# The second attention rewritten: context transposed by head, keys and values for their own heads only, plain fp32 products, division after the values

## The chip, the cores and the metric

The kernel runs on one core of a Trainium2 chip. The metric is the device time of one execution in microseconds, the median of the timed runs.

## The reference

Four layers follow one another on x (32 batches x 112 rows x 256); only the third is touched. It is an attention of 16 heads of 16 numbers in which head h sees only the context rows h, h + 16, h + 32 and so on: 23 of the 375 rows.

```python
def _L1_xattn_ref(hidden_states, key_value_states, Wq, bq, Wk, bk, Wv, bv, Wo, bo, stride):   # stride 16
    ...
    m = Tk // stride
    idx = jnp.arange(H)[:, None] + stride * jnp.arange(m)[None, :]
    Kg = jnp.take_along_axis(K, idx[None, :, :, None], axis=2)
    Vg = jnp.take_along_axis(V, idx[None, :, :, None], axis=2)
    scores = jnp.einsum('bhqd,bhkd->bhqk', Q, Kg) * scaling
    attn = jax.nn.softmax(scores, axis=-1)
    out = jnp.einsum('bhqk,bhkd->bhqd', attn, Vg)
    return out.transpose(0, 2, 1, 3).reshape(B, Tq, E) @ Wo.T + bo

x = x + jnp.tanh(g_xattn[0]) * _L0_xattn_ref(ctx_1024, _layernorm(x), ...)
x = x + jnp.tanh(g_ffn[0]) * _L0_ffn_ref(_layernorm(x), ...)
x = x + jnp.tanh(g_xattn[1]) * _L1_xattn_ref(_layernorm(x), ctx_1024, ..., 16)
x = x + jnp.tanh(g_ffn[1]) * _L1_ffn_ref(_layernorm(x), ...)
```

## The kernel before

The four layers are four blocks, each finished before the next begins. The second attention, `strided_attention`, goes through the 32 batches in a pipeline: in one step PE, ScalarE, VectorE and POOL work on batch s (scores and exponentials), t = s - 1 (values and output), f = s + 1 (context, keys, queries, values) and g = s + 2 (gathers). The eight expert rows of every token of the layer before are gathered here by POOL's indirect DMAs and added to x, with weights, by VectorE. The context is loaded by rows and transposed by PE; keys are projected for all 368 rows and masked, so that one product of 256 by 368 gives the scores of all heads; values likewise. Every product runs three times on fp32r parts (high times high, high times low, low times high), and ScalarE makes the high part and VectorE or POOL the low part of each operand. All engines take their instructions in the written order, and semaphores between them set the order around the change.

Of the kernel before, what the change touches and what calls it, by code (L numbers as in the profile page):

```python
# [4 lines left out]
F32 = mybir.dt.float32  # L5
# [1262 lines left out]
def pipeline_ahead(eng, nb, step):  # L1268

    step(None, None, None, Batch(0, 0))  # L1270
    for s in range(-1, 2):
        step(*(Batch(0, s + k) if s + k >= 0 else None for k in (0, -1, 1, 2)))
    with eng.Fori(0, (nb - 4) // 2) as i:
        for off in (2, 3):
            step(Batch(i, off), Batch(i, off - 1), Batch(i, off + 1), Batch(i, off + 2))
    for s in range(nb - 2, nb + 1):
        step(*(Batch(0, s + k) if s + k < nb else None for k in (0, -1, 1, 2)))


def strided_attention(nc, x, ys, slots, weights, ctx, gate_in, WqT, WkT, WvT, WoT, biasT, bo, row_mask, col_mask, x_out):  # L1280

    NB, Q, D = x.shape
    H = 16
    DH = D // H  # L1290
    TOP = slots.shape[2]
    PER = ctx.shape[1] // H
    KEYS = PER * H
    CC = D // 128
    chunks = [(k, min(128, KEYS - k)) for k in range(0, KEYS, 128)]
    KC = len(chunks)
    SCALE = float(DH) ** -0.5
    C_T, Z_Q, K_0, S_B, P_OUT, O_B = 0, 2, 3, 5, 6, 7

    with ExitStack() as st:  # L1300
        def sb(name, shape, dt=F32):
            return st.enter_context(nc.sbuf_tensor(name, shape, dt))
# [12 lines left out]
        gate = sb("c_gate", [Q, 1])
        rmask = sb("c_row_mask", [128, D])
        cmask = sb("c_col_mask", [128, CC, KEYS])
        ident = sb("c_ident", [128, 128])
        half = sb("c_half", [Q, 1])
        rows = [sb(f"c_rows{p}", [128, KC, D]) for p in range(2)]  # L1320
        x_in = [sb(f"c_x_in{p}", [Q, D]) for p in range(2)]
        x_res = [sb(f"c_x_res{p}", [Q, D]) for p in range(2)]
# [6 lines left out]
        rstd = sb("c_rstd", [Q, 1])  # L1329
        z = sb("c_z", [Q, D])  # L1330
        cT = split_sb("c_cT", [128, CC, KEYS])
        zT = split_sb("c_zT", [128, CC * Q])
        k32 = sb("c_k32", [128, CC, KEYS])
        kT = split_sb("c_kT", [128, CC, KEYS])
        qT = split_sb("c_qT", [128, CC * Q])
        v32 = sb("c_v32", [128, KC, D])
        v = [split_sb(f"c_v{p}", [128, KC, D]) for p in range(2)]
        peak = sb("c_peak", [Q, H])
        e32 = sb("c_e32", [Q, KEYS])
        total = sb("c_total", [Q, H])  # L1340
        inv = sb("c_inv", [Q, H])
        prob = sb("c_prob", [Q, KC * 128])
        pT = split_sb("c_pT", [128, KC * Q])
        oT = split_sb("c_oT", [128, CC * Q])
        ps = st.enter_context(nc.psum_tensor("c_ps", [128, 8, 512], F32))

        w_in, small_in, ident_ok, gate_ok, w_hi_ok, w_lo_ok, bo_ok = (
            sem(n) for n in ("c_w_in", "c_small_in", "c_ident_ok", "c_gate_ok", "c_w_hi_ok", "c_w_lo_ok", "c_bo_ok"))
        rows_in, x_in_in, slot_in, weight_in, stored = (
            [sem(f"c_{n}{p}") for p in range(2)] for n in ("rows_in", "x_in_in", "slot_in", "weight_in", "stored"))  # L1350
        arrived = [[sem(f"c_arrived{p}_{k}") for k in range(TOP)] for p in range(2)]
        added = sem("c_added")

        stats_done, mv_done, eps_done, rstd_done, z_done = (sem("c_" + n) for n in ("stats_done", "mv_done", "eps_done", "rstd_done", "z_done"))
        cT_mm, cT_hi_done, cT_done = (sem("c_" + n) for n in ("cT_mm", "cT_hi_done", "cT_done"))
        zT_mm, zT_hi_done, zT_done = (sem("c_" + n) for n in ("zT_mm", "zT_hi_done", "zT_done"))
        k_mm, k32_done, k_hi_done, k_done = (sem("c_" + n) for n in ("k_mm", "k32_done", "k_hi_done", "k_done"))
        q_mm, q_hi_done, q_done = (sem("c_" + n) for n in ("q_mm", "q_hi_done", "q_done"))
        v_mm, v32_done, v_hi_done, v_done = (sem("c_" + n) for n in ("v_mm", "v32_done", "v_hi_done", "v_done"))
        s_mm, peak_done, e32_done, exp_done, total_done, inv_done, prob_done = (  # L1360
            sem("c_" + n) for n in ("s_mm", "peak_done", "e32_done", "exp_done", "total_done", "inv_done", "prob_done"))
        pT_mm, pT_hi_done, pT_done = (sem("c_" + n) for n in ("pT_mm", "pT_hi_done", "pT_done"))
        o_mm, o_hi_done, o_done = (sem("c_" + n) for n in ("o_mm", "o_hi_done", "o_done"))
        out_mm, xb_done, out_done = (sem("c_" + n) for n in ("out_mm", "xb_done", "out_done"))
        pool_passed, dve_passed = sem("c_pool_passed"), sem("c_dve_passed")
        block = st.enter_context(nc.Block())

        def at(b):
            return bass.ds(b.count(1), 1)

        def heads(ap):

            return ap.rearrange("q (m h) -> q h m", h=H)

        @block.sync
        def _(sp):
            for n, m in enumerate((WqT, WkT, WvT, WoT)):
                sp.dma_start(raw[:, n, :], m.rearrange("p c o -> p (c o)")).then_inc(w_in, 16)

            def step(s, t, f, g):  # L1380
                if g is not None:
                    p = g.parity
                    if not g.first(2):
                        sp.wait_ge(cT_mm, g.count(1, -1))
                    whole = KEYS // 128
                    sp.dma_start(rows[p][:, 0:whole, :], ctx[at(g), 0:whole * 128, :].rearrange("a (k p) d -> p (a k) d", p=128)
                                 ).then_inc(rows_in[p], 16)
                    sp.dma_start(rows[p][0:KEYS - whole * 128, whole, :], ctx[at(g), whole * 128:KEYS, :].rearrange("a p d -> p (a d)")
                                 ).then_inc(rows_in[p], 16)
                    for dst, src, done in ((slot_now, slots, slot_in), (weight_now, weights, weight_in), (x_in, x, x_in_in)):  # L1390
                        if dst is slot_now and not g.first(2):
                            sp.wait_ge(added, g.count(TOP, -TOP))
                        if dst is x_in and not g.first(2):
                            sp.wait_ge(xb_done, g.count(1, -1))
                        sp.dma_start(dst[p][:, :], src[at(g), :, :].rearrange("a q d -> q (a d)")).then_inc(done[p], 16)

            pipeline_ahead(sp, NB, step)

        @block.gpsimd
        def _(pool):  # L1400
            make_identity(nc, pool, ident, ident_ok)
            nc.gpsimd.memset(half[:, :], -0.5).then_inc(ident_ok, 1)
            pool.wait_ge(gate_ok, 1)
            nc.gpsimd.tensor_scalar(bo_row[:, :], bo_row[:, :], gate[:, 0:1], None, MUL).then_inc(bo_ok, 1)
            pool.wait_ge(bo_ok, 1)
            pool.wait_ge(ident_ok, 3)

            def low(dst, src, ready, b, done):
                pool.wait_ge(ready, b.count(1, 1))
                nc.gpsimd.tensor_tensor(dst[1], src, dst[0].bitcast(F32), SUB).then_inc(done, 1)  # L1410

            def gather(g, start, stop):

# [872 lines left out]
```

## Time and profile before

| | before |
|---|---|
| median of 3 runs (lowest to highest) | 3177.77 us (3173.99 to 3182.73) |
| the profiled execution: its time, its span | 3176.41 us, 3174.7 us |
| PE, PEld busy | 2532.7 us (80%), 2312.7 us (73%) |
| DVE (VectorE) busy | 2058.1 us (65%) |
| ACT (ScalarE) busy | 1205.5 us (38%) |
| POOL (GpSimd) busy | 1588.5 us (50%) |
| first and last output addition of the second attention | 2289.3 us and 2807.7 us |

Busy shares are over the whole span, and so over four layers with different limits; what a change in one layer is worth is read from that layer's stretch alone. PEld is the loading of weights into TensorE, which overlaps PE.

### The profile page before, as it was taken

How to read it: one execution, taken by the hardware profiler on the slowest of the kernel's cores; microseconds unless marked ns; L12 is line 12 of the kernel's file. 1: busy time of each engine (PE TensorE's matmuls, PEld its weight loads, DVE VectorE, ACT ScalarE, POOL GpSimd, SP SyncE). 2: the span in 40 equal slices, each digit the busy share in tenths (PEclk: the TensorE clock that was granted, in tenths of full speed). 3: DMA queues.
4: the chain of work that ended last, by engine and by line, in shares of the span. 5: the costliest groups of instructions: out<-in, count | busy, mean ns of one | idle time of the engine just before them, and what ended most of it. 6: DMA issues, size and time to landing. Idle time of an engine off the chain costs nothing. (4 is left out here: it accounts for less than half of the span.)

```text
span 3174.7 us, 53907 instructions
## 1 busy us (share of the span) xinstructions
PE 2532.7 (80%) x16526; PEld 2312.7 (73%) x16526; DVE 2058.1 (65%) x4489; ACT 1205.5 (38%) x2556; POOL 1588.5 (50%) x1479
## 2 busy tenths in 40 slices
PE   4899999999999997095008989998577777758999
PEld 4799999999999895084008888887577666737887
DVE  3677777777777765868105555555688888864555
ACT  2344444444444442031006666665222222222332
POOL 1323232323232321078777888887677777723333
PEclk8899999999999998598559999999688989879999
DMA  2211211121112111032359999998333333310001
GB/s 76 76 57 56 75 57 60 59 73 55 58 55 78 55 46 51 14 121 93 108 155 286 297 292 300 300 295 265 104 92 90 86 90 86 87 53 26 15 10 47
DMA packets 272125, 341.04 MB, mean 107 GB/s; under 512 B 42187, under 2 KB 226966, under 8 KB 272054
## 3 DMA queue, kind: packets, MB, share of 16 engines
q1 hardware_dynamic: 239042, 272.81, 27.7%
q0 software_dynamic: 23040, 58.75, 6.0%
q10 hardware_dynamic: 9972, 8.58, 0.9%
q8 instruction: 38, 0.62, 0.1%
q14 instruction: 33, 0.27, 0.0%
HBM read 199.72 MB, written 136.55 MB: 106 GB/s over the span
## 5 line engine op out<-in xcount | busy, mean ns | idle before, releaser
L1798 POOL TENSOR_TENSOR r_w_lo<-r_w_raw,r_w_hi 128x768 fp32r<-128x768 f32 x176 | 325.2, 1848 | 106.5 <-ACT r_w_hi L1817 105.2
L477 ACT ACTIVATE probs<-score_ps,nmax 128x487 f32<-128x487 f32 x224 | 149.8, 669 | 513.5 <-DVE nmax L582 513.5
L1835 DVE TENSOR_TENSOR r_xT_lo<-r_turn_ps,r_xT_hi 128x512 fp32r<-128x512 f32 x176 | 121.7, 692 | 323.2 <-ACT r_xT_hi L1812 323.2
L2157 POOL DMA_INDIRECT slots_in<-g_z_now,g_slot_now x224 | 242.0, 1080 | 156.8 <-DMA g_slot_now<-g_slot 88.8
L1417 POOL DMA_INDIRECT c_got<-slots_out,c_slot x256 | 253.2, 989 | 65.3 <-issue 60.8
L1857 PE MATMUL r_turn_ps<-g_ident,r_rows 128*128 128x128 f32 x704 | 107.2, 275 | 198.5 <-DMA r_rows<-slots_in 198.4
L1817 ACT ACTIVATE r_w_hi<-r_w_raw 128x768 fp32r<-128x768 f32 x176 | 148.6, 845 | 297.2 <-DMA r_w_raw<-in_L_ffn_packed 296.4
L1857 PEld LDWEIGHTS r_turn_ps<-g_ident,r_rows 128*128 128x128 f32 x704 | 82.0, 142 | 199.6 <-DMA r_rows<-slots_in 199.5
L595 DVE TENSOR_TENSOR pT_lo<-turn_ps,pT_hi 125x512 fp32r<-125x512 f32 x224 | 152.8, 682 | 77.1 <-ACT pT_hi L470 77.1
L74 PE MATMUL r_up_ps<-r_xT_hi,r_w_hi 128*128 128x256 f32 x704 | 200.3, 285 | 1.1 <-POOL r_w_lo L1798 1.1
L76 PE MATMUL r_up_ps<-r_xT_hi,r_w_lo 128*128 128x256 f32 x704 | 200.1, 284 | 0.0
L75 PE MATMUL r_up_ps<-r_xT_lo,r_w_hi 128*128 128x256 f32 x704 | 200.0, 284 | 0.0
L74 PE MATMUL score_ps<-xT_hi,qk_hi 128*128 128x488 f32 x448 | 191.3, 427 | 0.0
L74 PE MATMUL fill_ps<-pT_hi,xn_hi 125*128 125x448 f32 (+1 forms) x512 | 188.9, 369 | 2.9 <-issue 2.5
L1533 DVE SCALAR_TENSOR_TENSOR c_x_in<-c_got,c_weight,c_x_in 112x256 f32<-112x256 f32 x256 | 179.9, 703 | 12.8 <-DMA c_got<-slots_out,c_slot 7.1
L76 PE MATMUL fill_ps<-pT_hi,xn_lo 125*128 125x448 f32 (+1 forms) x512 | 187.1, 365 | 0.0
L1054 POOL TENSOR_TENSOR L_h_lo<-L_h,L_h_hi 128x512 fp32r<-128x512 f32 x70 | 90.9, 1299 | 191.7 <-ACT L_h_hi L1092 191.7
L75 PE MATMUL fill_ps<-pT_lo,xn_hi 125*128 125x448 f32 (+1 forms) x512 | 186.6, 364 | 0.0
L76 PE MATMUL score_ps<-xT_hi,qk_lo 128*128 128x488 f32 x448 | 173.6, 388 | 0.0
L75 PE MATMUL score_ps<-xT_lo,qk_hi 128*128 128x488 f32 x448 | 173.2, 387 | 0.0
L595 DVE TENSOR_TENSOR px_lo<-fill_ps,px_hi 128x448 fp32r<-128x448 f32 x128 | 79.4, 621 | 140.5 <-ACT px_hi L470 139.7
L590 DVE TENSOR_SCALAR probs<-probs,rinv 128x487 f32<-128x487 f32 x224 | 164.8, 736 | 7.9
(386 smaller groups left out, 9273.2 us busy)
## 6 DMA issues: line engine op xcount, KB each, us to landing
r_w_raw<-in_L_ffn_packed SPq DMA_DIRECT2D x176, 384.0 KB, 4.1
slots_in<-zeros SPq DMA_DIRECT2D x32, 1408.0 KB, 9.4
r_rows<-slots_in SPq DMA_DIRECT2D x176, 256.0 KB, 4.2
slots_out<-r_y SPq DMA_DIRECT2D x176, 256.0 KB, 4.2
ctx_raw<-in_ctx SPq DMA_DIRECT2D x32, 375.0 KB
c_rows<-in_ctx SPq DMA_DIRECT2D x32, 256.0 KB, 3.5
c_got<-slots_out,c_slot POOLq DMA_INDIRECT x256, 2.7
L_w_raw<-in_L_ffn_packed SPq DMA_DIRECT2D x10, 384.0 KB, 3.0
```

Source lines behind the costliest of these rows:

```text
L74: nc.tensor.matmul(out, lh, rh, start=start, stop=False)
L75: nc.tensor.matmul(out, lh, rl, start=False, stop=False)
L76: return nc.tensor.matmul(out, ll, rh, start=False, stop=stop)
L477: nc.scalar.activation(probs[n][:, :], score_ps[:, n, 0:KEYS], ACT.Exp, bias=nmax[:, n:n + 1], accum_out=rowsum[:, n:n + 1]).then_inc(exp_ ...
L590: nc.vector.tensor_scalar(probs[n][:, :], probs[n][:, :], rinv[:, n:n + 1], None, MUL).then_inc(probs_done, 1)
L595: nc.vector.tensor_tensor(dst[1], src, dst[0].bitcast(F32), SUB).then_inc(done, 1)
L1417: nc.gpsimd.indirect_dma_start(out=got[p][k][:, :], out_offset=None, in_=ys, in_offset=bass.IndirectOffsetOnAxis(ap=slot_now[p][:, k:k + 1 ...
L1533: nc.vector.scalar_tensor_tensor(out=x_in[p][:, :], in0=got[p][k][:, :], scalar=weight_now[p][:, k:k + 1], in1=x_in[p][:, :], op0=MUL, op1 ...
L1798: nc.gpsimd.tensor_tensor(lo[:, :], buf(w_raw, d)[:, :], hi[:, :].bitcast(F32), SUB).then_inc(w_done, 1)
L1817: nc.scalar.activation(buf(w, d)[0][:, :], buf(w_raw, d)[:, :], ACT.Copy).then_inc(w_hi_done, 1)
L1857: last = nc.tensor.transpose(turn_ps[:, a.off % 2, n * SLOTS + s * 128:n * SLOTS + (s + 1) * 128], buf(rows, a)[:, s, n * 128:(n + 1) * 12 ...
L2157: nc.gpsimd.indirect_dma_start(out=xs, out_offset=bass.IndirectOffsetOnAxis(ap=slot_now[n][:, k:k + 1], axis=0), in_=z_now[n][:, :], in_of ...
```

## The change

The host lays the context out as `ctx_T`: transposed and with the 23 keys of a head side by side. Keys of heads 0 to 7 are multiplied with the first half of the output numbers only, and likewise heads 8 to 15; values in four chunks of four heads (92 keys, 64 numbers). All matrix products are single ones in plain fp32. The exponentials are transposed and multiplied undivided with values that have a column of ones for each head, so that the product gives the totals too; the output is then divided, and transposed once more by PE. The output bias is added by a product with a row of ones. POOL has no tensor operations left but the two for the deviation, z is made by ScalarE, x_in has four buffers and takes the output in place, and the loop body holds four batches instead of two.

```diff
-    C_T, Z_Q, K_0, S_B, P_OUT, O_B = 0, 2, 3, 5, 6, 7
+    K_B, V_B, S_B, ZQ_B, P_B, O_B, X_B = range(7)
...
-        cT = split_sb("c_cT", [128, CC, KEYS])
-        kT = split_sb("c_kT", [128, CC, KEYS])
-        prob = sb("c_prob", [Q, KC * 128])
+        cT = [sb(f"c_cT{p}", [128, CC, KEYS]) for p in range(2)]
+        kT = sb("c_kT", [128, CC, HALF])
+        v = [sb(f"c_v{p}", [CK, KC, OW]) for p in range(2)]
...
         # POOL
             def step(s, t, f, g):
                 if g is not None:
-                    wait_apart(pool, slot_in[g.parity], g.uses(1), pool_passed)
-                gather(g, 0, 2)
+                    wait_apart(pool, slot_in[g.parity], g.uses(2, 1), pool_passed)
+                    gather(g, 0, 4)
                 if f is not None:
                     wait_apart(pool, mv_done, f.count(1, 1), pool_passed)
                     nc.gpsimd.tensor_scalar(var_eps[:, :], mv[:, 1:2], LN_EPS, None, ADD).then_inc(eps_done, 1)
                     pool.wait_ge(eps_done, f.count(1, 1))
                     nc.gpsimd.tensor_tensor(rstd[:, :], var_eps[:, :], half[:, :], ALU.pow).then_inc(rstd_done, 1)
-                if s is not None:
...
-                    nc.gpsimd.tensor_tensor(x_res[s.parity][:, :], x_in[s.parity][:, :], bo_row[:, :], ADD).then_inc(xb_done, 1)
-                gather(g, 2, 4)
-                if f is not None:
-                    low([u[:, :, :] for u in kT], k32[:, :, :], k_hi_done, f, k_done)
-                gather(g, 4, TOP)
...
+                if g is not None:
+                    gather(g, 4, TOP)
...
         # ScalarE
+                    nc.scalar.activation(pT[:, :], pT_ps, ACT.Copy).then_inc(pT_done, 1)
...
+                    nc.scalar.activation(z[:, :], x_in[f.off % 4][:, :], ACT.Identity, bias=shift[:, 0:1], scale=rstd[:, 0:1]).then_inc(z_done, 1)
...
+                    nc.scalar.activation(zT[:, :], zT_ps, ACT.Copy).then_inc(zT_done, 1)
...
         # VectorE
             def step(s, t, f, g):
                 if f is not None:
-                    low([u[:, :, :] for u in cT], ps[:, C_T:C_T + CC, 0:KEYS], cT_hi_done, f, cT_done)
-                if t is not None:
-                    low([u[:, :] for u in pT], ps[:, P_OUT, 0:KC * Q], pT_hi_done, t, pT_done)
-                add(f, 3, TOP)
+                    add(f, 5, TOP)
+                    spread(f)
...
+                    nc.vector.scalar_tensor_tensor(out=shift[:, :], in0=mv[:, 0:1], scalar=-1.0, in1=rstd[:, :], op0=MUL, op1=MUL
+                                                   ).then_inc(shift_done, 1)
...
+                    for o in range(CC):
+                        last = nc.vector.scalar_tensor_tensor(out=kT[:, o, :], in0=k_ps[:, o * HALF:(o + 1) * HALF],
+                                                              scalar=bias[:, CC + o:CC + o + 1], in1=kmask[:, :], op0=ADD, op1=MUL)
...
-                    nc.vector.tensor_reduce(total[:, :], heads(e32[:, :]), AX.X, ADD).then_inc(total_done, 1)
...
-                    nc.vector.reciprocal(inv[:, :], total[:, :]).then_inc(inv_done, 1)
...
-                    nc.vector.tensor_tensor(heads(prob[:, 0:KEYS]), heads(e32[:, :]),
-                                            inv[:, :].unsqueeze(2).broadcast_to([Q, H, PER]), MUL).then_inc(prob_done, 1)
+                    nc.vector.reciprocal(inv[:, :].rearrange("q (k h) -> q k h", k=KC), by_chunk[:, :, CD:OW]).then_inc(inv_done, 1)
...
+                    nc.vector.tensor_tensor(o32[:, :].rearrange("q (k h d) -> q k h d", k=KC, h=CH),
+                                            by_chunk[:, :, 0:CD].rearrange("q k (h d) -> q k h d", h=CH),
+                                            inv[:, :].rearrange("q (k h) -> q k h", k=KC).unsqueeze(3).broadcast_to([Q, KC, CH, DH]),
+                                            MUL).then_inc(o32_done, 1)
+                if g is not None:
+                    add(g, 0, 2)
...
+                    nc.vector.tensor_tensor(v[f.parity][:, :, 0:CD], v_ps.rearrange("p (k w) -> p k w", k=KC),
+                                            vmask[:, 0:CD].unsqueeze(1).broadcast_to([CK, KC, CD]), MUL).then_inc(v_done, 1)
...
+                    nc.vector.scalar_tensor_tensor(out=x_in[lane][:, :], in0=out_ps, scalar=gate[:, 0:1], in1=x_in[lane][:, :],
+                                                   op0=MUL, op1=ADD).then_inc(out_done, 1)
+                if g is not None:
+                    add(g, 2, 5)
...
         # PE: pT(t), scores(s), keys(f), o(t), values(f) 0 to 2, zT(f), oT(t), values(f) 3, q(f), out(t)
+                        last = nc.tensor.transpose(pT_ps[:, k * Q:(k + 1) * Q], e32[:, k * CK:(k + 1) * CK], ident[0:Q, 0:Q])
...
+                        last = nc.tensor.matmul(s_ps[:, o * HALF:(o + 1) * HALF], qT[:, o * Q:(o + 1) * Q], kT[:, o, :], start=True, stop=True)
...
+                            last = nc.tensor.matmul(k_ps[:, o * HALF:(o + 1) * HALF], wk[:, c, o * 128:(o + 1) * 128],
+                                                    cT[f.parity][:, c, o * HALF:(o + 1) * HALF], start=c == 0, stop=c == CC - 1)
...
+                        last = nc.tensor.matmul(o_ps[:, k * OW:(k + 1) * OW], pT[:, k * Q:(k + 1) * Q], v[t.parity][:, k, :], start=True, stop=True)
...
+                            last = nc.tensor.matmul(q_ps[:, o * Q:(o + 1) * Q], wq[:, c, o * 128:(o + 1) * 128],
+                                                    zT[:, c * Q:(c + 1) * Q], start=c == 0, stop=c == CC - 1)
...
+                        nc.tensor.matmul(out_ps, oT[:, c * Q:(c + 1) * Q], wo[:, c, :], start=c == 0, stop=False)
+                    nc.tensor.matmul(out_ps, ones[:, :], bo_row[:, :], start=False, stop=True).then_inc(out_mm, 1)
```

## Rows read from the trace of the kernel before

**Rows 1.** Busy time by engine in one stretch of the second attention.
```profile
core 0: us, PE busy (x) PEld busy (x) DVE busy (x) ACT busy (x) POOL busy (x), PEclk, DMA share, GB/s
...
2400.00:2500.00 100.00, 72.58 (x480) 68.67 (x479) 88.75 (x173) 27.62 (x66) 78.20 (x83) 0.88 0.33 91
```

**Rows 2.** One line's instructions: duration ns min/median/max, first and last start us.
```profile
L1602 DVE SCALAR_TENSOR_TENSOR c_x_res<-c_ps,c_gate,c_x_res x32: 453/468/485, 2289.3 to 2807.7; 112x256 f32<-112x256 f32 x32
...
L1533 DVE SCALAR_TENSOR_TENSOR c_x_in<-c_got,c_weight,c_x_in x256: 464/485/2711, 2238.5 to 2780.9; 112x256 f32<-112x256 f32 x128
```

**Rows 3.** Costliest groups by shape, 2310 to 2563.2 us (busy, mean ns | idle before).
```profile
L1417 POOL DMA_INDIRECT c_got<-slots_out,c_slot x117 | 115.0, 983 | 29.3 <-issue 27.6
...
L1533 DVE SCALAR_TENSOR_TENSOR c_x_in<-c_got,c_weight,c_x_in 112x256 f32<-112x256 f32 x118 | 84.7, 718 | 2.6
...
L1410 POOL TENSOR_TENSOR c_kT_lo<-c_k,c_kT_hi 128x736 fp32r<-128x736 f32 x15 | 28.2, 1879 | 15.5 <-ACT c_kT_hi L1463 15.5
...
L1589 DVE TENSOR_TENSOR c_prob<-c_e,c_inv 112x368 f32<-112x368 f32 x14 | 17.5, 1248 | 0.5
...
L1622 PE MATMUL c_ps<-c_ident,c_rows 128*128 128x128 f32 x56 | 10.9, 293 | 8.5 <-DVE c_v L1597 8.4
```

More of the change, by code:

```diff
@@ L1265, in softmax_top2_ffn, with count, uses, __add__ @@
         dense_experts(nc, "L1_", X, zT, coef, packed, x_out)
[L1268 to L1275, printed above, removed]
+class Step(Batch):
+    def count(self, per, k=0):
+        return self.i * (4 * per) + (self.off * per + k)
+    def uses(self, buffers, k=0):
+        return self.i * (16 * 4 // buffers) + 16 * (self.off // buffers + k)
+    def __add__(self, d):
+        return Step(self.i, self.off + d)
+def pipeline_by_four(eng, nb, step):
+    for s in range(-2, 2):
+        step(*(Step(0, s + k) if 0 <= s + k < nb else None for k in (0, -1, 1, 2)))
+    with eng.Fori(0, (nb - 4) // 4) as i:
+        for off in range(2, 6):
+            step(Step(i, off), Step(i, off - 1), Step(i, off + 1), Step(i, off + 2))
     for s in range(nb - 2, nb + 1):
-        step(*(Batch(0, s + k) if s + k < nb else None for k in (0, -1, 1, 2)))
-def strided_attention(nc, x, ys, slots, weights, ctx, gate_in, WqT, WkT, WvT, WoT, biasT, bo, row_mask, col_mask, x_out):
+        step(*(Step(0, s + k) if 0 <= s + k < nb else None for k in (0, -1, 1, 2)))
+def strided_attention(nc, x, ys, slots, weights, ctx_T, gate_in, WqT, WkT, WvT, WoT, biasT, bo, key_mask, value_mask, x_out):
     NB, Q, D = x.shape
@@ L1291, in strided_attention @@
     TOP = slots.shape[2]
-    PER = ctx.shape[1] // H
-    KEYS = PER * H
     CC = D // 128
-    chunks = [(k, min(128, KEYS - k)) for k in range(0, KEYS, 128)]
-    KC = len(chunks)
+    KEYS = ctx_T.shape[3]
+    PER = KEYS // H
+    HALF = KEYS // CC
+    KC = 4
+    CH = H // KC
+    CK = KEYS // KC
+    CD = CH * DH
+    OW = CD + CH
     SCALE = float(DH) ** -0.5
-    C_T, Z_Q, K_0, S_B, P_OUT, O_B = 0, 2, 3, 5, 6, 7
+    K_B, V_B, S_B, ZQ_B, P_B, O_B, X_B = range(7)
+    assert (NB - 4) % 4 == 0
     with ExitStack() as st:
@@ L1329, in strided_attention @@
         rstd = sb("c_rstd", [Q, 1])
+        shift = sb("c_shift", [Q, 1])
         z = sb("c_z", [Q, D])
-        cT = split_sb("c_cT", [128, CC, KEYS])
-        zT = split_sb("c_zT", [128, CC * Q])
-        k32 = sb("c_k32", [128, CC, KEYS])
-        kT = split_sb("c_kT", [128, CC, KEYS])
-        qT = split_sb("c_qT", [128, CC * Q])
-        v32 = sb("c_v32", [128, KC, D])
-        v = [split_sb(f"c_v{p}", [128, KC, D]) for p in range(2)]
+        zT = sb("c_zT", [128, CC * Q])
+        kT = sb("c_kT", [128, CC, HALF])
@@ L1345, in strided_attention @@
         ps = st.enter_context(nc.psum_tensor("c_ps", [128, 8, 512], F32))
[L1347 to L1350, printed above, removed]
+        w_in, small_in, ident_ok, gate_ok, heads_ok = (
+            sem(n) for n in ("c_w_in", "c_small_in", "c_ident_ok", "c_gate_ok", "c_heads_ok"))
@@ L1351, in strided_attention @@
+        cT_in, slot_in, weight_in = ([sem(f"c_{n}{p}") for p in range(2)] for n in ("cT_in", "slot_in", "weight_in"))
+        x_in_in, stored = ([sem(f"c_{n}{p}") for p in range(4)] for n in ("x_in_in", "stored"))
         arrived = [[sem(f"c_arrived{p}_{k}") for k in range(TOP)] for p in range(2)]
         added = sem("c_added")
-        stats_done, mv_done, eps_done, rstd_done, z_done = (sem("c_" + n) for n in ("stats_done", "mv_done", "eps_done", "rstd_done", "z_done"))
-        cT_mm, cT_hi_done, cT_done = (sem("c_" + n) for n in ("cT_mm", "cT_hi_done", "cT_done"))
@@ L1365, in strided_attention @@
+        s_mm, peak_done, e32_done, exp_done = (sem("c_" + n) for n in ("s_mm", "peak_done", "e32_done", "exp_done"))
+        pT_mm, pT_done, o_mm, inv_done, o32_done, oT_mm, oT_done = (
+            sem("c_" + n) for n in ("pT_mm", "pT_done", "o_mm", "inv_done", "o32_done", "oT_mm", "oT_done"))
+        out_mm, out_done = sem("c_out_mm"), sem("c_out_done")
         pool_passed, dve_passed = sem("c_pool_passed"), sem("c_dve_passed")
@@ L1371, in heads, with rows_of @@
         def heads(ap):
-            return ap.rearrange("q (m h) -> q h m", h=H)
+            return ap.rearrange("q (h m) -> q h m", h=H)
+        def rows_of(ap):
+            return ap.rearrange("a q d -> q (a d)")
+        k_ps = ps[:, K_B, 0:KEYS]
+        v_ps = ps[0:CK, V_B, 0:KC * CD]
+        s_ps = ps[0:Q, S_B, 0:KEYS]
+        zT_ps = ps[:, ZQ_B, 0:CC * Q]
+        q_ps = ps[:, ZQ_B, CC * Q:2 * CC * Q]
+        pT_ps = ps[0:CK, P_B, 0:KC * Q]
+        o_ps = ps[0:Q, O_B, 0:KC * OW]
+        oT_ps = ps[:, O_B, KC * OW:KC * OW + CC * Q]
@@ L1375, in _, with load_rows, load_keys @@
+        out_ps = ps[0:Q, X_B, 0:D]
         @block.sync
         def _(sp):
-            for n, m in enumerate((WqT, WkT, WvT, WoT)):
-                sp.dma_start(raw[:, n, :], m.rearrange("p c o -> p (c o)")).then_inc(w_in, 16)
+            def load_rows(g):
+                p = g.parity
+                if not g.first(2):
+                    sp.wait_ge(added, g.count(TOP, -TOP))
+                sp.dma_start(slot_now[p][:, :], rows_of(slots[at(g), :, :])).then_inc(slot_in[p], 16)
+                sp.dma_start(weight_now[p][:, :], rows_of(weights[at(g), :, :])).then_inc(weight_in[p], 16)
+                if not g.first(4):
+                    sp.wait_ge(stored[g.off % 4], g.uses(4))
+                sp.dma_start(x_in[g.off % 4][:, :], rows_of(x[at(g), :, :])).then_inc(x_in_in[g.off % 4], 16)
+            def load_keys(g):
+                p = g.parity
+                if not g.first(2):
+                    sp.wait_ge(v_mm, g.count(1, -1))
+                sp.dma_start(cT[p][:, :, :], ctx_T[at(g), :, :, :].rearrange("a p c k -> p (a c) k")).then_inc(cT_in[p], 16)
@@ L1390, in step @@
[L1390 to L1395, printed above, removed]
@@ L1397, in _ @@
-            pipeline_ahead(sp, NB, step)
+                    load_rows(g)
+                    if g.first(1):
+                        for n, m in enumerate((WqT, WkT, WvT, WoT)):
+                            sp.dma_start(raw[:, n, :], m.rearrange("p c o -> p (c o)")).then_inc(w_in, 16)
+                    load_keys(g)
+            pipeline_by_four(sp, NB, step)
         @block.gpsimd
@@ L1401, in _ @@
             make_identity(nc, pool, ident, ident_ok)
+            nc.gpsimd.memset(ones[:, :], 1.0).then_inc(ident_ok, 1)
             nc.gpsimd.memset(half[:, :], -0.5).then_inc(ident_ok, 1)
[L1403 to L1410, printed above, removed]
-            def gather(g, start, stop):
-                if g is not None:
-                    p = g.parity
-                    for k in range(start, stop):
-                        nc.gpsimd.indirect_dma_start(out=got[p][k][:, :], out_offset=None, in_=ys,
-                                                     in_offset=bass.IndirectOffsetOnAxis(ap=slot_now[p][:, k:k + 1], axis=0)
-                                                     ).then_inc(arrived[p][k], 16)
+            pool.wait_ge(ident_ok, 4)
+            def gather(g, start, stop):
+                p = g.parity
+                for k in range(start, stop):
+                    nc.gpsimd.indirect_dma_start(out=got[p][k][:, :], out_offset=None, in_=ys,
+                                                 in_offset=bass.IndirectOffsetOnAxis(ap=slot_now[p][:, k:k + 1], axis=0)
+                                                 ).then_inc(arrived[p][k], 16)
             def step(s, t, f, g):
                 if g is not None:
-                    wait_apart(pool, slot_in[g.parity], g.uses(1), pool_passed)
-                gather(g, 0, 2)
+                    wait_apart(pool, slot_in[g.parity], g.uses(2, 1), pool_passed)
+                    gather(g, 0, 4)
                 if f is not None:
@@ L1457, in _, with biased @@
             nc.scalar.activation(gate[:, :], gate[:, :], ACT.Tanh).then_inc(gate_ok, 1)
-            act.wait_ge(w_in, 64)
-            nc.scalar.activation(w[0][:, :, :], raw[:, :, :], ACT.Copy).then_inc(w_hi_ok, 1)
-            def high(dst, src, ready, b, done):
-                act.wait_ge(ready, b.count(1, 1))
-                nc.scalar.activation(dst[0], src, ACT.Copy).then_inc(done, 1)
-            def high_biased(pair, bank, c, b):
-                cols = slice(c * Q, (c + 1) * Q)
-                return nc.scalar.activation(pair[0][:, cols], ps[:, bank, cols], ACT.Identity, bias=bias[:, b:b + 1])
+            def biased(dst, src, first_bias):
+                for c in range(CC):
+                    cols = slice(c * Q, (c + 1) * Q)
+                    last = nc.scalar.activation(dst[:, cols], src[:, cols], ACT.Identity, bias=bias[:, first_bias + c:first_bias + c + 1])
+                return last
             def step(s, t, f, g):
-                if f is not None:
-                    high([u[:, :, :] for u in cT], ps[:, C_T:C_T + CC, 0:KEYS], cT_mm, f, cT_hi_done)
                 if t is not None:
-                    high([u[:, :] for u in pT], ps[:, P_OUT, 0:KC * Q], pT_mm, t, pT_hi_done)
+                    act.wait_ge(pT_mm, t.count(1, 1))
+                    if not t.first(1):
+                        act.wait_ge(o_mm, t.count(1))
+                    nc.scalar.activation(pT[:, :], pT_ps, ACT.Copy).then_inc(pT_done, 1)
                 if s is not None:
@@ L1477, in step @@
                 if t is not None:
+                    act.wait_ge(oT_mm, t.count(1, 1))
                     if not t.first(1):
                         act.wait_ge(out_mm, t.count(1))
-                    act.wait_ge(o_mm, t.count(1, 1))
-                    for c in range(CC):
-                        last = high_biased(oT, O_B, c, 2 * CC + c)
-                    last.then_inc(o_hi_done, 1)
+                    biased(oT, oT_ps, 2 * CC).then_inc(oT_done, 1)
                 if f is not None:
+                    act.wait_ge(q_mm, f.count(1, 1))
@@ L1485, in step @@
                     if not f.first(1):
                         act.wait_ge(s_mm, f.count(1))
[L1487 to L1501 removed]
+                    biased(qT, q_ps, 0).then_inc(q_done, 1)
@@ L1502, in step @@
                 if t is not None:
                     act.wait_ge(out_done, t.count(1, 1))
-                    act.dma_start(x_out[at(t), :, :].rearrange("a q d -> q (a d)"), x_res[t.parity][:, :]).then_inc(stored[t.parity], 16)
-            pipeline_ahead(act, NB, step)
-            for p in range(2):
-                act.wait_ge(stored[p], 16 * (NB // 2))
+                    act.dma_start(rows_of(x_out[at(t), :, :]), x_in[t.off % 4][:, :]).then_inc(stored[t.off % 4], 16)
+            pipeline_by_four(act, NB, step)
@@ L1510, in _ @@
+            for p in range(4):
+                act.wait_ge(stored[p], 16 * (NB // 4))
         @block.vector
         def _(dve):
-            nc.vector.memset(prob[:, :], 0.0)
-            dve.wait_ge(w_hi_ok, 1)
-            nc.vector.tensor_tensor(w[1][:, :, :], raw[:, :, :], w[0][:, :, :].bitcast(F32), SUB).then_inc(w_lo_ok, 1)
             dve.wait_ge(small_in, 16 * 5)
-            def low(dst, src, ready, b, done):
-                dve.wait_ge(ready, b.count(1, 1))
-                nc.vector.tensor_tensor(dst[1], src, dst[0].bitcast(F32), SUB).then_inc(done, 1)
+            for p in range(2):
+                for k in range(KC):
+                    last = nc.vector.tensor_copy(v[p][:, k, CD:OW], vmask[:, CD:OW])
@@ new lines, in add, with spread @@
+                    nc.vector.scalar_tensor_tensor(out=x_in[lane][:, :], in0=got[p][k][:, :], scalar=weight_now[p][:, k:k + 1],
+                                                   in1=x_in[lane][:, :], op0=MUL, op1=ADD).then_inc(added, 1)
+            def spread(f):
+                dve.wait_ge(added, f.count(TOP, TOP))
+                nc.vector.bn_stats(stats[:, :], x_in[f.off % 4][:, :]).then_inc(stats_done, 1)
+                if not f.first(1):
+                    dve.wait_ge(shift_done, f.count(1))
+                wait_apart(dve, stats_done, f.count(1, 1), dve_passed)
+                nc.vector.bn_aggr(mv[:, :], stats[:, :]).then_inc(mv_done, 1)
@@ L1558, in step @@
-                if f is not None:
+                        dve.wait_ge(z_done, f.count(1))
+                    nc.vector.scalar_tensor_tensor(out=shift[:, :], in0=mv[:, 0:1], scalar=-1.0, in1=rstd[:, :], op0=MUL, op1=MUL
+                                                   ).then_inc(shift_done, 1)
                     dve.wait_ge(k_mm, f.count(1, 1))
                     if not f.first(1):
-                        dve.wait_ge(k_done, f.count(1))
-                    for c in range(CC):
-                        last = nc.vector.scalar_tensor_tensor(out=k32[:, c, :], in0=ps[:, K_0 + c, 0:KEYS],
-                                                              scalar=bias[:, CC + c:CC + c + 1], in1=cmask[:, c, :],
-                                                              op0=ADD, op1=MUL)
-                    last.then_inc(k32_done, 1)
@@ L1615, in step @@
-            def step(s, t, f, g):
-                if f is not None:
-                    pe.wait_ge(rows_in[f.parity], f.uses(1) + f.uses(1))
-                    if not f.first(1):
-                        pe.wait_ge(v32_done, f.count(1))
-                    for c in range(CC):
-                        for k, (k0, n) in enumerate(chunks):
-                            last = nc.tensor.transpose(ps[:, C_T + c, k0:k0 + n], rows[f.parity][0:n, k, c * 128:(c + 1) * 128],
-                                                       ident[0:n, 0:n])
-                    last.then_inc(cT_mm, 1)
+            pe.wait_ge(ident_ok, 3)
@@ new lines, in _, with values @@
+            pe.wait_ge(w_in, 64)
+            pe.wait_ge(small_in, 16 * 5)
+            def values(f, start, stop):
+                p = f.parity
+                for k in range(start, stop):
+                    for c in range(CC):
+                        last = nc.tensor.matmul(v_ps[:, k * CD:(k + 1) * CD], cT[p][:, c, k * CK:(k + 1) * CK],
+                                                wv[:, c, k * CD:(k + 1) * CD], start=c == 0, stop=c == CC - 1)
+                return last
+            def step(s, t, f, g):
@@ L1625, in step @@
                 if t is not None:
-                    pe.wait_ge(prob_done, t.count(1, 1))
+                    pe.wait_ge(exp_done, t.count(1, 1))
                     if not t.first(1):
-                        pe.wait_ge(out_done, t.count(1))
+                        pe.wait_ge(pT_done, t.count(1))
                     for k in range(KC):
-                        last = nc.tensor.transpose(ps[:, P_OUT, k * Q:(k + 1) * Q], prob[:, k * 128:(k + 1) * 128], ident[0:Q, 0:Q])
+                        last = nc.tensor.transpose(pT_ps[:, k * Q:(k + 1) * Q], e32[:, k * CK:(k + 1) * CK], ident[0:Q, 0:Q])
@@ L1649, in step @@
                     pe.wait_ge(pT_done, t.count(1, 1))
+                    if t.first(2):
+                        pe.wait_ge(heads_ok, 1)
                     pe.wait_ge(v_done, t.count(1, 1))
-                    for c in range(CC):
-                        for k, (_, n) in enumerate(chunks):
-                            last = mm3(nc, ps[:, O_B, c * Q:(c + 1) * Q], [u[0:n, k, c * 128:(c + 1) * 128] for u in v[t.parity]],
-                                       [u[0:n, k * Q:(k + 1) * Q] for u in pT], k == 0, k == KC - 1)
+                    for k in range(KC):
+                        last = nc.tensor.matmul(o_ps[:, k * OW:(k + 1) * OW], pT[:, k * Q:(k + 1) * Q], v[t.parity][:, k, :], start=True, stop=True)
                     last.then_inc(o_mm, 1)
                 if f is not None:
+                    if not f.first(1):
+                        pe.wait_ge(v_done, f.count(1))
+                    values(f, 0, 3)
                     pe.wait_ge(z_done, f.count(1, 1))
                     for c in range(CC):
-                        last = nc.tensor.transpose(ps[:, Z_Q, c * Q:(c + 1) * Q], z[:, c * 128:(c + 1) * 128], ident[0:Q, 0:Q])
+                        last = nc.tensor.transpose(zT_ps[:, c * Q:(c + 1) * Q], z[:, c * 128:(c + 1) * 128], ident[0:Q, 0:Q])
                     last.then_inc(zT_mm, 1)
-                if f is not None:
-                    for k, (k0, n) in enumerate(chunks):
-                        for c in range(CC):
-                            last = mm3(nc, ps[0:n, C_T + k // 2, (k % 2) * D:(k % 2 + 1) * D],
-                                       [u[:, c, k0:k0 + n] for u in cT], [u[:, c, :] for u in wv], c == 0, c == CC - 1)
-                    last.then_inc(v_mm, 1)
+                if t is not None:
+                    pe.wait_ge(o32_done, t.count(1, 1))
+                    for c in range(CC):
+                        last = nc.tensor.transpose(oT_ps[:, c * Q:(c + 1) * Q], o32[:, c * 128:(c + 1) * 128], ident[0:Q, 0:Q])
+                    last.then_inc(oT_mm, 1)
+                if f is not None:
+                    values(f, 3, KC).then_inc(v_mm, 1)
                     pe.wait_ge(zT_done, f.count(1, 1))
@@ L2264 @@
     arrays["L1_xattn_biasT"] = np.concatenate([given[f"L1_xattn_{b}"].reshape(2, 128).T for b in ("bq", "bk", "bv")], axis=1)
-    heads, keys, dims = 16, given["ctx_1024"].shape[1] // 16 * 16, given["x"].shape[2]
-    dim_head = np.arange(dims) // (dims // heads)
-    arrays["L1_row_mask"] = (np.arange(128)[:, None] % heads == dim_head[None, :]).astype(np.float32)
-    arrays["L1_col_mask"] = by_partition((dim_head[:, None] == np.arange(keys)[None, :] % heads).astype(np.float32))
+    ctx, heads = given["ctx_1024"], 16
+    nb, per, dims = ctx.shape[0], ctx.shape[1] // heads, ctx.shape[2]
+    by_head = ctx[:, :per * heads].reshape(nb, per, heads, dims).transpose(0, 3, 2, 1).reshape(nb, dims // 128, 128, heads * per)
+    arrays["ctx_T"] = by_head.transpose(0, 2, 1, 3)
+    wide, half, chunk = dims // heads, heads // 2, heads // 4
+    arrays["L1_key_mask"] = (np.arange(half * wide)[:, None] // wide == np.arange(half * per)[None, :] // per).astype(np.float32)
+    head_of = np.concatenate([np.arange(chunk * wide) // wide, np.arange(chunk)])
+    arrays["L1_value_mask"] = (np.arange(chunk * per)[:, None] // per == head_of[None, :]).astype(np.float32)
     nc = bacc.Bacc("TRN2", target_bir_lowering=False, num_devices=1)
```

197 lines of the change are left out of this document (61 added, 136 removed).

## The prediction

> The change acts only on the second attention: 32 batches, one every (2807.7-2289.3)/31 = 16.7 us [rows 2]. VectorE sets that pace, busy 89 of 100 us, with POOL at 78 and PE at 73 [rows 1].
>
> VectorE carries much that goes. Its eight additions of gathered rows take 718 ns on average, though 485 ns is the median and 2711 the worst [rows 2, 3]: I read the long ones as additions that run beside POOL's tensor operations, such as the 1.88 us subtraction for the keys [rows 3]. All of POOL's large subtractions go, so eight additions should cost 8 x 0.485 = 3.9 us, not 5.7. The 1.25 us normalisation of the probabilities [rows 3] becomes one of 256 columns, and the remainders for context, queries, values, probabilities and output, the totals and half of the key columns go too. Of the 14.8 us that VectorE is busy per batch I expect 8.5 left.
>
> POOL keeps its eight gathers. Each takes 0.98 us and, with 27.6 us of issue over 117, comes every 1.24 us [rows 3]: 9.9 us. With the two small operations for the deviation and their waits that is 11 us, the new floor.
>
> PE multiplies 3104 columns per batch in plain fp32, where it had about 16100 split ones. The nearest price is the f32 transpose, 10.9/56 = 0.195 us per 128 columns [rows 3]; so the products would take 4.7 us, eight transposes 1.4. Products may well cost twice that, and PE's clock, 0.88 of full now [rows 1], may fall as it waits more. One loop remains through all engines: last additions, statistics, POOL's deviation, z, its transpose, the query and output products, the output addition, next additions. I estimate 11 to 13 us for it.
>
> So a batch takes about 11.9 us: 4.8 less, times 32 is 154, plus a few us from the weights no longer split at the start. That gives 3020 us. The strongest way to the other side: plain products cost three times the transposes' rate, 14 us, PE fills 15.5 us and exposes 2 us of waits on the loop; then a batch takes 17.5 us and the kernel 3203 us.
>
> I predict 3020 us, range 2985 to 3068; faster 0.95, within 0.3% 0.02, slower 0.03.

## The result, and the profile after

| | before | after |
|---|---|---|
| median of 4 runs (lowest to highest) | 3177.89 us (3173.99 to 3182.73) | 3002.01 us (2998.6 to 3005.5) |
| the profiled execution's span | 3174.7 us | 2996.9 us |
| first and last output addition | 2289.3 and 2807.7 us | 2269.2 and 2629.1 us |
| one batch | 16.72 us | 11.61 us |

The ratio is 0.9446, 95% interval 0.9429 to 0.9463: 175.9 us less. The last output addition comes 178.6 us earlier: 20.1 us of that are there at the first output addition already, and the other 158.5 us are 31 steps, each shorter by 5.11 us. All of the gain lies in the second attention.

From the page of the kernel after, busy time and share of the span:

```profile
PE 2436.3 (81%) x15726; PEld 2188.4 (73%) x15726; DVE 1812.2 (60%) x4175; ACT 1156.4 (39%) x2459; POOL 1433.2 (48%) x1351
```

From the windows view of the kernel after, the stretch that answers to [rows 1], and from the view of one line's instructions, its output addition, which answers to the first of [rows 2]:

```profile
core 0: us, PE busy (x) PEld busy (x) DVE busy (x) ACT busy (x) POOL busy (x), PEclk, DMA share, GB/s
2400.00:2500.00 100.00, 83.19 (x480) 69.81 (x479) 63.53 (x159) 25.71 (x65) 72.33 (x83) 0.77 0.44 127
```

```profile
L1571 DVE SCALAR_TENSOR_TENSOR c_x_in<-c_ps,c_gate,c_x_in x32: 483/484/485, 2269.2 to 2629.1; 112x256 f32<-112x256 f32 x32
```

VectorE's busy share fell from 89 to 64 of 100 us and POOL's from 78 to 72, and the step is shorter too: VectorE now works 7.4 us a batch instead of 14.8, POOL 8.4 instead of 13.1. PE is busy 83 of 100 us at a mean granted clock of 0.77.

The groups by shape of the kernel after, from 2310 to 2563.2 us, answer to [rows 3]:

```profile
L1426 POOL DMA_INDIRECT c_got<-slots_out,c_slot x170 | 167.3, 984 | 49.3 <-issue 44.1 <-DVE c_mv L1522 3.0 <-DMA c_slot<-row_slots 2.1
L1513 DVE SCALAR_TENSOR_TENSOR c_x_in<-c_got,c_weight,c_x_in 112x256 f32<-112x256 f32 x170 | 82.6, 486 | 5.1
...
L1614 PE MATMUL c_ps<-c_cT,c_w 128*128 128x184 f32 x168 | 35.0, 360 | 0.0
```

The additions (L1513) take 486 ns, where they took 718; the gathers (L1426) are as they were, 984 ns. A product in plain fp32 leaves two records. In the run of PE's work from 2411.70 us, at a granted clock of 1.00 (2.4 GHz), four products of 184 columns took 1.41 us:

```profile
2411.73 1.41 PE L1614 MATMUL c_ps<-c_cT,c_w 128*128 128x184 f32 x8
```

That is 1.92 ns a column, or 4.6 cycles at that clock, weight loads included. Products of fp32r parts in the layer before it, at a granted clock of 1.00 as well, start 0.12 us apart with 256 columns, which is 0.47 ns a column:

```profile
2201.17 0.28 PE L74 MATMUL r_up_ps<-r_xT_hi,r_w_hi 128*128 128x256 f32 x1
2201.29 0.28 PE L75 MATMUL r_up_ps<-r_xT_lo,r_w_hi 128*128 128x256 f32 x1
```

The Trainium skill's page "FP8 and Floating Point Precision" ("TensorE Precision Notes") gives four passes through the array for true fp32; the trace agrees, with 4.1 times the time of an fp32r column.

### The profile page after: what moved, and what is told of

The parts are those of the page before. It is cut to its first block and busy times, and to the rows that moved or that the text cites. A ratio compares the mean times of both kernels' runs of the same rounds, so it can differ in the third digit from the quotient of the medians.

```text
span 2996.9 us, 51610 instructions
## 1 busy us (share of the span) xinstructions
PE 2436.3 (81%) x15726; PEld 2188.4 (73%) x15726; DVE 1812.2 (60%) x4175; ACT 1156.4 (39%) x2459; POOL 1433.2 (48%) x1351
## 5 line engine op out<-in xcount | busy, mean ns | idle before, releaser
L1426 POOL DMA_INDIRECT c_got<-slots_out,c_slot x256 | 251.6, 983 | 77.0 <-issue 68.1
L453 POOL TENSOR_TENSOR xn_lo<-ln,xn_hi 112x256 fp32r<-112x256 f32 x32 | 23.6, 738 | 291.1 <-ACT xn_hi L470 291.1
```

Of the source, the lines that this page charges most:

```text
L1426: nc.gpsimd.indirect_dma_start(out=got[p][k][:, :], out_offset=None, in_=ys, in_offset=bass.IndirectOffsetOnAxis(ap=slot_now[p][:, k:k + 1 ...
```

## What held the steps before

The trace of before holds two things that the prediction did not weigh when it named VectorE as what sets the pace. The first is POOL's own waits in the second attention before (engine, line, what it waited for: us in total, times, longest), over the same 253.2 us, which are 15.1 steps:

```profile
POOL c_got L1417 <- issue: 27.6, 106, 0.3
POOL c_kT_lo L1410 <- ACT c_kT_hi L1463: 15.5, 15, 1.0
POOL c_var_eps L1428 <- DVE c_mv L1557: 10.6, 15, 1.8
```

Each gather is followed by about 0.3 us of issue that no busy share counts. The prediction counted it for the kernel after, and not here. With it POOL had 13.1 + 27.6/15.1 = 14.9 us of work in a step of 16.7, and waited for others (15.5 + 10.6)/15.1 = 1.7 us. It had as much work as VectorE (14.8 us). The second is what the timeline (start us, duration us, engine) shows when both meet:

```profile
2413.82 4.51 DVE L1533 SCALAR_TENSOR_TENSOR c_x_in<-c_got,c_weight,c_x_in 112x256 f32<-112x256 f32 x5
...
2414.24 1.31 POOL L1445 TENSOR_TENSOR c_v_lo<-c_v,c_v_hi 128x512 fp32r<-128x512 f32 x1
...
2415.49 0.99 POOL L1446 TENSOR_TENSOR c_v_lo<-c_v,c_v_hi 112x256 fp32r<-112x256 f32 x1
```

While POOL makes the low parts of the values, from 2414.24 to 2416.48 us, five additions that take 2.4 us elsewhere fill 4.51 us. The 2.1 us more are nearly the 2.24 us in which POOL works. The Trainium skill's page "SBUF — State Buffer" ("SBUF: two separate sides") says that a GpSimd operation that reads SBUF and a VectorE operation with two SBUF inputs take one pair of ports as an exclusive lock, for the whole instruction. The runs below agree: an addition takes 718 ns on average with POOL's subtractions and 481 ns without them.

So there were three theories: VectorE alone set the pace; PE's columns did; or VectorE and POOL together did, each nearly full, and each holding up the other.

## The experiments

All of them change the second attention only. Steps are from the first to the last of 32 output additions, divided by 31.

| what was changed | median | ratio, 95% interval | gain | one batch |
|---|---|---|---|---|
| before, one product for three | 3166.55 us | 0.9968 (0.9955 to 0.998) | 10 us | 16.40 us |
| before, without POOL's subtractions | 3110.75 us | 0.9793 (0.9777 to 0.9809) | 66 us | 14.69 us |
| before, without VectorE's subtractions | 3156.28 us | 0.9931 (0.9914 to 0.9947) | 20 us | 16.07 us |
| before, without either | 3037.20 us | 0.9555 (0.9539 to 0.9571) | 140 us | 12.43 us |
| the same with one product for three | 3028.21 us | 0.9528 (0.9512 to 0.9544) | 149 us | 12.12 us |
| after, with six gathers | 2975.79 us | 0.9366 (0.9348 to 0.9383) | 201 us | 11.07 us |

### One product for three

```diff
+def mm1(nc, out, left, right, start, stop):
+    (lh, _), (rh, _) = left, right
+    return nc.tensor.matmul(out, lh, rh, start=start, stop=stop)
...
-                        last = mm3(nc, ps[0:Q, S_B, 0:KEYS], [u[:, c * Q:(c + 1) * Q] for u in qT],
+                        last = mm1(nc, ps[0:Q, S_B, 0:KEYS], [u[:, c * Q:(c + 1) * Q] for u in qT],
                                    [u[:, c, :] for u in kT], c == 0, c == CC - 1)
```

> The kernel before with one product (high times high) in place of three everywhere in the second attention; every split is still made, so VectorE, ScalarE and POOL do what they did. It computes lower precision there. VectorE theory: before, VectorE's own 14.8 us of work in a step of 16.7 set the pace; PE at 12 us a step was not it. The step loses at most the 1 to 1.5 us in which VectorE stood idle: 3178 falls by 10 to 45 us. PE theory: the columns multiplied set the pace; with a third of them the step falls to 13 us or less, the kernel by over 100 us.

The five other groups of products are changed alike. The gain is 10 us, 0.3 us a step. A third of the columns buys next to nothing while the other engines are full. In the windows view of this run PE is still busy 51 of 100 us, as its clock has gone to the lower level, 0.50 (1.2 GHz):

```profile
2400.00:2500.00 100.00, 51.39 (x202) 43.55 (x201) 86.05 (x173) 27.65 (x66) 78.20 (x82) 0.50 0.33 90
```

PE's columns were not what held the steps.

### Without POOL's subtractions

```diff
-        kT = split_sb("c_kT", [128, CC, KEYS])
+        kT = (sb("c_kT_hi", [128, CC, KEYS], F32R),) * 2
...
-        v = [split_sb(f"c_v{p}", [128, KC, D]) for p in range(2)]
+        v = [(sb(f"c_v{p}_hi", [128, KC, D], F32R),) * 2 for p in range(2)]
...
-                if f is not None:
-                    low([u[:, :, :] for u in kT], k32[:, :, :], k_hi_done, f, k_done)
...
-                    nc.gpsimd.tensor_tensor(lo[:, 0:last, :], v32[:, 0:last, :], hi[:, 0:last, :].bitcast(F32), SUB)
-                    nc.gpsimd.tensor_tensor(lo[0:n, last, :], v32[0:n, last, :], hi[0:n, last, :].bitcast(F32), SUB).then_inc(v_done, 1)
...
-                    pe.wait_ge(k_done, s.count(1, 1))
+                    pe.wait_ge(k_hi_done, s.count(1, 1))
```

> The kernel before without POOL's three subtractions per batch (keys 1.88 us, values 1.31 and 0.95 us); the products take the high part where the low one was, so PE's work is unchanged. VectorE theory with a port that both engines need: additions on VectorE fall from 718 ns on average to about 500, VectorE has 1.7 us less to do, and the step falls by 1.5 to 2 us: 3178 falls by 50 to 65 us although no instruction of VectorE went. Without such an exchange between the engines (POOL is 78% busy and sets nothing): the additions stay at 718 ns and the kernel within 10 us of 3178.

The gain is 66 us, 2.03 us a step, with no instruction of VectorE removed. Its groups by shape (busy us, mean ns of one):

```profile
L1524 DVE SCALAR_TENSOR_TENSOR c_x_in<-c_got,c_weight,c_x_in 112x256 f32<-112x256 f32 x132 | 63.5, 481 | 3.6 <-DMA c_x_in<-x 0.7
...
L1580 DVE TENSOR_TENSOR c_prob<-c_e,c_inv 112x368 f32<-112x368 f32 x17 | 13.8, 814 | 0.6
```

Eight additions of 481 instead of 718 ns are 1.9 us, and the normalisation of the probabilities takes 814 instead of 1248 ns: 2.3 us of VectorE's time were time in which it was held by POOL. VectorE's whole busy time fell from 14.8 to 12.8 us a batch, as much as the step did. In this run VectorE is what is full, and POOL waits for its statistics 56.0 us in 253, where it waited 10.6:

```profile
POOL c_var_eps L1428 <- DVE c_mv L1548: 56.0, 16, 4.4
```

### Without VectorE's subtractions

```diff
-        cT = split_sb("c_cT", [128, CC, KEYS])
+        cT = (sb("c_cT_hi", [128, CC, KEYS], F32R),) * 2
...
-                    low([u[:, :, :] for u in cT], ps[:, C_T:C_T + CC, 0:KEYS], cT_hi_done, f, cT_done)
...
-                    low([u[:, :] for u in pT], ps[:, P_OUT, 0:KC * Q], pT_hi_done, t, pT_done)
...
-                    low_biased(oT, O_B, 2 * CC, o_hi_done, t, o_done)
...
-                    low([u[:, :] for u in zT], ps[:, Z_Q, 0:CC * Q], zT_hi_done, f, zT_done)
...
-                    low_biased(qT, Z_Q, 0, q_hi_done, f, q_done)
```

The tiles zT, qT, pT and oT lose their low part as cT does, and PE waits for the high parts.

> The kernel before without the remainders that VectorE makes (context 0.92 us, probabilities 0.50, z 0.38, output 0.57, queries 0.56: 2.9 us a step); the products take the high part in their place, POOL's subtractions and PE's work stay. VectorE theory: the step falls by 2 to 2.9 us until PE's work and its wait for z set it, 3178 falls by 65 to 95 us. PE theory: only the hops between ScalarE's and VectorE's parts go from PE's path, about 1 us a step, 3178 falls by 35 us or less.

The gain is 20 us, where 65 to 95 were expected if VectorE alone set the pace: it did not. Of the 2.9 us that were taken from it, 0.65 us reached the step, and most of the rest came back as time behind POOL. The group and the timeline show where:

```profile
L1581 DVE TENSOR_TENSOR c_prob<-c_e,c_inv 112x368 f32<-112x368 f32 x15 | 32.6, 2176 | 0.5
```

```profile
2403.11 1.75 POOL L1410 TENSOR_TENSOR c_kT_lo<-c_k,c_kT_hi 128x736 fp32r<-128x736 f32 x1 [1.03 <-ACT c_kT_hi L1463]
...
2403.26 2.24 DVE L1581 TENSOR_TENSOR c_prob<-c_e,c_inv 112x368 f32<-112x368 f32 x1
```

The normalisation takes 2176 ns on average where it took 1248: it now comes 0.15 us after POOL's subtraction for the keys (1.75 us) has begun, and ends 0.64 us after that one's end. VectorE also waits more, for x and for gathered rows (the first two rows below; it stood 2.6 us before its additions in the kernel before), and POOL waits for VectorE's statistics 2.6 us in 253, before 10.6:

```profile
DVE c_x_in L1533 <- DMA c_x_in<-x: 12.2, 15, 2.7
DVE c_x_in L1533 <- DMA c_got<-slots_out,c_slot: 7.4, 11, 1.0
POOL c_var_eps L1428 <- DVE c_mv L1553: 2.6, 3, 1.0
```

So POOL is what is full in this run. The 20 us alone would fit the theory of PE's path as well (35 us or less); POOL's waits and the next run speak for POOL.

### Without either, and then with one product

The edits of the two runs above together; then `mm1` as well.

> The kernel before without any subtraction for low parts, neither POOL's three nor VectorE's five; the high part stands in for the low one, and PE still makes three products of everything. Alone, POOL's gave 66 us and VectorE's 20. Theory of two full engines: before, POOL (16.7 us a step with its issue time, 1.7 of it waits) and VectorE (14.8 of 16.7 busy) filled the step together and held each other up, so that either one's relief is capped by the other; together they give more than the sum, 95 to 120 us, until PE at 12 us a step with its wait for z sets it at about 13.3 us. Theory of separate costs: the two add, 82 to 90 us.

> The same, and one product (high times high) in place of three as well; context transposes, projection of all 368 keys over 256 numbers, masks and division of the probabilities stay as before. Theory of full engines: PE, worth 10 us alone while the other two were full, is now worth more, because it is what is left: the kernel falls by 125 to 150 us in all, the step to 12.0 to 12.8 us, and the layout by head with the division moved adds only the rest up to 176. Theory of separate costs: 66 + 20 + 10, so 90 to 100 us in all, and the layout is worth some 80 us.

The pair gains 140 us, where the two alone give 66 and 20: they do not add, and the pair is worth more than even the theory of two full engines had put on it (95 to 120 us). The step is 12.43 us, shorter than the 13.3 expected; PE does its three products within it at a higher clock, in 11.2 us a step where they took 12.1:

```profile
2400.00:2500.00 100.00, 89.89 (x646) 85.22 (x644) 83.13 (x172) 35.11 (x85) 74.48 (x88) 0.95 0.44 121
```

PE is busy 90 of 100 us at a mean granted clock of 0.95, where it had 0.88. One product for three brings 9 us more (149), with the clock at 0.59. The total lies in the range that was expected, 125 to 150 us, but its reason does not hold: PE's columns are worth no more here than the 10 us that they gave alone.

```profile
2400.00:2500.00 100.00, 64.97 (x278) 57.29 (x279) 84.10 (x175) 36.86 (x88) 75.13 (x88) 0.59 0.45 122
```

What the changed layout would give with all subtractions kept was not run.

### After, with six gathers

VectorE still makes eight additions; the last two read the sixth gathered tile again.

```diff
-                    gather(g, 4, TOP)
+                    gather(g, 4, TOP - 2)
...
-                    dve.wait_ge(arrived[p][k], g.uses(2, 1))
-                    nc.vector.scalar_tensor_tensor(out=x_in[lane][:, :], in0=got[p][k][:, :], scalar=weight_now[p][:, k:k + 1],
+                    if k < TOP - 2:
+                        dve.wait_ge(arrived[p][k], g.uses(2, 1))
+                    nc.vector.scalar_tensor_tensor(out=x_in[lane][:, :], in0=got[p][min(k, TOP - 3)][:, :], scalar=weight_now[p][:, k:k + 1],
```

> The changed kernel with six gathers per batch instead of eight; VectorE still makes eight additions (the last two read the sixth gathered tile), so only POOL's queue is shorter, by 2.5 us a step. POOL theory: at 10.5 us of gathers, their issue and the deviation in a step of 11.6, POOL sets the pace of the changed kernel; the step falls to about 10 us and 3002 falls by 40 to 60 us. Loop theory: additions, statistics, z, query and output products and back set it, with PE at half clock in every other step; the step stays within 0.4 us, 3002 falls by 12 us or less.

The time is 26 us less than the changed kernel's 3002.01, which lies between the two expectations and fits neither: 0.54 us a step, and 4.8 us up to the first output. Of the 2.5 us that POOL lost per step it spends most waiting. Waits, in the changed kernel first, then in this run:

```profile
DVE c_x_in L1571 <- PE c_ps L1652: 63.7, 21, 4.2
...
POOL c_var_eps L1436 <- DVE c_mv L1522: 17.5, 11, 2.1
```

```profile
DVE c_x_in L1572 <- PE c_ps L1653: 64.6, 22, 4.2
POOL c_var_eps L1436 <- DVE c_mv L1523: 61.4, 23, 4.5
```

POOL's wait for the statistics grows from 17.5 to 61.4 us, and VectorE's for PE's output product stays (63.7, 64.6). Read from these waits, the step is for the most part the way through all engines, PE among them; no run shortened that way itself. The timeline of the changed kernel (z's transpose, query product and output addition) shows two steps of unequal length:

```profile
2400.74 0.48 DVE L1571 SCALAR_TENSOR_TENSOR c_x_in<-c_ps,c_gate,c_x_in 112x256 f32<-112x256 f32 x1 [4.19 <-PE c_ps L1652]
...
2405.23 0.23 POOL L1436 TENSOR_SCALAR c_var_eps<-c_mv 112x1 f32<-112x1 f32 x1 [1.56 <-DVE c_mv L1522]
...
2407.12 0.41 PE L1631 MATMUL c_ps<-c_ident,c_z 112*128 112x112 f32 x2 [0.63 <-ACT c_z L1472]
...
2408.18 1.10 PE L1643 MATMUL c_ps<-c_zT,c_w 128*128 128x112 f32 x8
...
2410.79 0.48 DVE L1571 SCALAR_TENSOR_TENSOR c_x_in<-c_ps,c_gate,c_x_in 112x256 f32<-112x256 f32 x1 [1.98 <-PE c_ps L1652]
...
2416.43 0.25 POOL L1436 TENSOR_SCALAR c_var_eps<-c_mv 112x1 f32<-112x1 f32 x1
...
2418.22 0.63 PE L1631 MATMUL c_ps<-c_ident,c_z 112*128 112x112 f32 x2 [3.35 <-ACT c_z L1472]
...
2419.95 2.00 PE L1643 MATMUL c_ps<-c_zT,c_w 128*128 128x112 f32 x8
...
2424.81 0.48 DVE L1571 SCALAR_TENSOR_TENSOR c_x_in<-c_ps,c_gate,c_x_in 112x256 f32<-112x256 f32 x1 [4.20 <-PE c_ps L1652]
```

The first step, from 2400.74 to 2410.79, takes 10.05 us; the second, to 2424.81, takes 14.02. In the second, the statistics are ready at 2415.16, but POOL has one more gather to issue and comes to the deviation (L1436) at 2416.43; PE stands 3.35 us before z's transpose, and the same eight records of the query product then take 2.00 us instead of 1.10. The windows view gives a granted clock of 0.50 from 2418.2 to 2424.8 us, and 0.90 in the step before it:

```profile
2411.70:2413.20 1.50, 1.50 (x13) 1.49 (x12) 1.34 (x3) 0.54 (x1) 1.20 (x2) 1.00 0.52 153
2416.50:2418.20 1.70, 0.00 (x0) 0.00 (x0) 0.83 (x4) 0.90 (x2) 1.43 (x3) 0.86 0.53 150
2418.20:2424.80 6.60, 6.48 (x23) 4.55 (x24) 1.92 (x5) 1.55 (x5) 5.05 (x6) 0.50 0.31 86
2402.50:2410.80 8.30, 7.57 (x53) 6.46 (x52) 5.80 (x17) 2.56 (x7) 5.32 (x7) 0.90 0.45 128
```

That late gathers start this is read from the one stretch; that they cost about half a microsecond a step is what the run shows.

## Why the prediction was right, and where it was not

The time: 3020 us were predicted, within 2985 to 3068, and 3002.01 measured. The main cause of the gain is that the subtractions that make the low fp32r parts of the operands are gone from POOL and VectorE at once. With both left out of the kernel before, and all of its products and its layout kept, it gained 140 of the 176 us; with POOL's alone 66, with VectorE's alone 20. The rest of the change (the layout by head, plain products, the division after the values, the earlier start) adds 36 us on top of that; 13 of these are the earlier first output addition (2282.2 against 2269.2 us). What the rest would give by itself, with the subtractions kept, was not run. Leaving the subtractions out also spares PE the hop from ScalarE's part to the other engine's, which no run took apart from the work itself.

- That VectorE alone sets the pace before was the step that missed. VectorE, busy 14.8 of 16.7 us, was half of it. POOL was put at its busy share, 78%, which leaves out some 0.3 us of issue after each gather; the prediction counted that for the kernel after and not for the one before. With it POOL had 14.9 us of work and 1.7 us of waits for others. Taking 2.9 us of work from VectorE alone gained 0.65 us a step, as VectorE then stood behind POOL's subtractions and waited for what POOL brings.
- That the additions would fall from 718 to 485 ns once POOL's tensor operations went was right: 486 ns after, and 481 ns with nothing but POOL's subtractions removed.
- That VectorE would have 8.5 us left was near: 7.4 us.
- That POOL would be at 11 us, the floor, was right in size (8.4 us busy and 2.0 us of issue) but not as a floor: with two gathers fewer, 2.5 us of POOL's work, the step fell only from 11.61 to 11.07 us. The longer part, by the waits, is the loop through the engines, forecast at 11 to 13 us; no run shortened that loop by itself.
- That PE does not set the pace before was right: with one product in place of three the kernel before became only 10 us shorter. The price of the plain products, taken from a transpose, was too low, 4.7 us for 3104 columns, 1.52 ns each; the keys' took 1.92 ns a column at full clock, and the whole of PE's work 9.7 us a step at a mean clock of 0.77, not 6.1. The fall of the clock, from 0.88, was named as a risk and came.
- That a batch would take 11.9 us was near: 11.61, a gain of 5.11 us instead of 4.8. In part that is luck. The 11.9 us rest on an estimate of 11 to 13 us for the loop that was not added up, and it held although PE's work, part of which lies on that loop, took 3.6 us more than its price.
- That gathers come every 1.24 us does not follow from the row it was read from, which gives 0.98 + 27.6/117 = 1.22 us; in the kernel after they come every 1.24 us.
- "A few us" at the start was the mis-sized term: 20.1 us. POOL's first gather starts 8.3 us earlier (2225.34 against 2233.65 us), because it waits no longer for the gate and all small loads, and in the steps that fill the pipeline the shorter work counts before any output: with the subtractions left out and the old start kept, the first output addition came 7.1 us earlier. The timelines of before and after, POOL alone:

```profile
2231.75 0.94 POOL L1404 TENSOR_SCALAR c_bo<-c_bo,c_gate 112x256 f32<-112x256 f32 x1 [8.95 <-ACT c_gate L1457]
...
2233.65 2.99 POOL L1417 DMA_INDIRECT c_got<-slots_out,c_slot  x1 [0.96 <-POOL c_bo L1404]
```

```profile
2225.34 0.97 POOL L1426 DMA_INDIRECT c_got<-slots_out,c_slot  x1 [2.86 <-DMA c_slot<-row_slots]
```

## What to carry to other kernels

Judge an engine that issues indirect DMAs by its waits, not by its busy share, which leaves out the issue time. When two engines are both near full and need each other, relieving one shows too little (20 and 66 us here) and relieving both shows the whole (140 us): try the pair before calling either free. Where a POOL operation with two SBUF inputs met VectorE operations with two SBUF inputs, it cost VectorE nearly its own time again (2.1 us for 2.24 us), so a subtraction put on POOL to spare VectorE may spare little.

## What the runs showed of the hardware

- A VectorE operation with two SBUF inputs did not share with a POOL subtraction of two SBUF tensors, it was held until that ended: a normalisation that takes 814 ns alone took 2.24 us beside a POOL subtraction of 1.75 us. Gathers by POOL did not slow the additions: 486 ns in the kernel after, with eight gathers in every step.
- Fewer columns can cost PE its clock: with one product in place of three in the kernel before, the granted clock was 0.50 instead of 0.88, and PE was still busy 51 instead of 73 of 100 us. With the subtractions left out instead, and so shorter waits of PE (for z, 17.4 us in 253 instead of 45.9), it rose to 0.95.
